# A decoder layer on eight cores: attention outputs of three head groups as 32-row blocks of four heads

## The chip, the cores and the metric

The kernel runs on 8 cores of one Trainium2 chip. The time is device microseconds of the slowest core, the median of several runs. Each core computes 128 of the 1024 output rows (batch 2, length 512) and needs nothing of the others: core c works on batch c // 4 with the sequence rolled so that its own 128 rows come first.

## The reference

```
x = x + attn(layernorm(x))      # 16 query heads, 4 key heads (groups of 4 query heads), head size 64, rope, ALiBi, softmax
x = x + xattn(layernorm(x), ctx) # 8 heads over 32 context positions, masked
x = x + ffn_block(layernorm(x))  # 16-head attention of head size 8, projection, then an expert MLP (8 experts, argmax gate)

out = einsum('bhqk,bhkd->bhqd', softmax(q k^T / 8 + slope * rel), v)   # first attention, per head
out = out.transpose(0, 2, 1, 3).reshape(b, l, H * HD) @ Wo
```

All is float32. The change is in the first attention: for each head, the product of the softmax numerators with v, the division by their sum, and the product with Wo.

## The kernel before

The first attention is computed transposed: keys on the 128 partitions, the 512 queries along the row. `PLAN`, built by `attention_plan`, is one list of entries; TensorE, VectorE, ScalarE and GpSimd each walk through the same list in the same order and execute the entries that are theirs (the `attention(e)` function of each engine), with semaphores between them. The list is made of 16 slots, one for each head v, and four positions t in each slot, one for each 128 keys. Below, "(6, 2)" is position 2 of slot 6. In each position:

- TensorE computes a matmul for row maxima, `("sq", n, t)` (L518), ahead of the scores by six entries, so that the maxima of head 6 are finished in slot 5; it goes to one of two banks `MAXB`, so that it waits for the VectorE maximum (L904) of two entries before. Then it computes two score matmuls, `("st", v, t)` (L546, L547), into one of two banks `STB`.
- VectorE reduces the maxima bank (L904). ScalarE takes the exponential of the scores into `probs` (L1183).
- At t = 3 four small matmuls (L532) turn the maxima of the next head into a row of `ROWB`, which ScalarE copies (L1177) into the score operand.
- GpSimd adds the four `probs` tiles of each head into `psums` (L1298).

The entries `put(slot, position, ...)` lay the rest between them. The projections `("proj", i, ..)` of the queries and keys of later groups (L493) are rotated by ScalarE copies (`swap`, L1147) and VectorE products with cosine and sine and a sum (L868, L880, L895); they are rounded and sent by DMA from the SP queue into the score operands.

For each pair p of heads, before: `("pv", p, t)` multiplies v (64 columns) with `probs` for each of two heads into rows 0 to 63 and 64 to 127 of `OUTB` (L554), two positions at a time, in slot 2p+3; ScalarE copies the bank to `otsb` (L1187). `("den", p)` (L576) sums `psums` over the partitions with a matrix of ones, in slot 2p+4; ScalarE copies it to `dsb` (L1193); VectorE takes the reciprocal in four pieces, one per position of the next slot (L916), and multiplies `otsb` by it (L924); `("wo", p)` (L585) multiplies with Wo, and VectorE adds the result to the residual `xres` (L931). `den`, `wo`, the projections, the two value projections `v` and the two preparations of the cross attention `prep` take turns in the two banks `MISC` (`TURNS`, `take`). The last two pairs have a schedule of their own at the end. The other parts, cross attention and the third sublayer (from about 137 us), are not touched.

`keep_warm` issues matmuls whose result is not used.

Of the kernel before, what the change touches and what calls it, by code (L numbers as in the profile page):

```python
# [53 lines left out]
EARLY = (1, 3)  # L54
# [9 lines left out]
def job_of(g, p):  # L64
    return JOBS.index(("q", g, p))

# [16 lines left out]
def attention_plan():  # L83
# [30 lines left out]
    for p in range(PAIRS - 2):  # L114
        v = 2 * p + 2
        put(v + 1, 0, ("pv", p, 0), ("pv", p, 1))
        put(v + 1, 2, ("pv", p, 2), ("pv", p, 3))
        put(v + 1, 3, ("pvout", p))
        put(v + 2, 0, ("den", p))
        put(v + 2, 2, ("denout", p))  # L120
        put(v + 2, 3, ("rc", p, 0))
        if v + 4 < H:
            for c in range(1, QT):
                put(v + 3, c - 1, ("rc", p, c))
            put(v + 3, 3, ("norm", p))
            put(v + 4, 1, ("wo", p))
            put(v + 4, 3, ("res", p))
        else:
            put(v + 3, 0, ("rc", p, 1), ("rc", p, 2), ("rc", p, 3), ("norm", p))
            put(v + 3, 2, ("wo", p))  # L130
            put(H, 0, ("res", p))

    p = PAIRS - 2
    put(H - 2, 3, ("pv", p, 0), ("pv", p, 1))
    put(H - 1, 1, ("pv", p, 2), ("pv", p, 3), ("pvout", p), ("den", p))
    put(H - 1, 2, *[("rc", p, c) for c in range(QT)], ("norm", p))
    put(H, 0, *[("pv", p + 1, t) for t in range(QT)], ("den", p + 1), ("wo", p), ("wo", p + 1, 0), ("wo", p + 1, 1))
    put(H, 1, ("pvout", p + 1), ("res", p), ("rc", p + 1), ("res", p + 1, 0), ("res", p + 1, 1))
    for v in range(H + 1):
# [9 lines left out]
        if v < H:  # L149
# [6 lines left out]
TURNS = [e for e in PLAN if e[0] in ("v", "prep") or e[0] == "proj" and e[1] not in EARLY or e[:1] + e[2:] == ("wo",)  # L156
         or e[0] == "den" and e[1] < PAIRS - 2]


def turn(e):  # L160

    return TURNS.index(e) % 2, TURNS.index(e) // 2


def frees(e):

    return sum(u[0] != "den" for u in TURNS[TURNS.index(e) % 2:TURNS.index(e) + 1:2])


def uses(bank):  # L170
    return sum(u[0] != "den" for u in TURNS[bank::2])

# [25 lines left out]
def decoder_kernel(nc, x, mask, first_w, rest_w, cos_sin, w_v, wo_att, aux_q, aux_k, prep_w, prep_ctx, bo_x, ln_cols, w_msa, w_mv, w_proj, split_cols, gate_w, gate_b, expert_id, w1, w2, out):  # L198
    ctx = ExitStack()
    with ctx:  # L200
# [40 lines left out]
        psums = sb("psums", [P, 4, L])  # L241
# [11 lines left out]
        keyw = sb("keyw", [P, XH * S2])  # L253
        valw = sb("valw", [P, 2, D])
# [16 lines left out]
        vall = psums[:].rearrange("p a l -> p (a l)").rearrange("p (t h c) -> p t h c", t=QT, h=MH)  # L271
# [22 lines left out]
        MAXB, STB, ROWB, OUTB, MISC = bank[0:2], bank[2:4], bank[4], bank[5], bank[6:8]  # L294

        def den_bank(p):
            return MISC[turn(("den", p))[0]] if p < PAIRS - 2 else ROWB
# [10 lines left out]
        a_misc = [sem(f"a_misc{n}") for n in range(2)]  # L308
        a_mfree = [sem(f"a_mfree{n}") for n in range(2)]
# [28 lines left out]

        def early_bank(i, turned):

            return STB[turned] if i == 1 else OUTB
# [30 lines left out]
        def _(sp):  # L372
# [42 lines left out]
            sp.dma_start(wos[:], wo_att).then_inc(s_wo, 16)  # L415
# [26 lines left out]
        def _(pe):  # L442
# [20 lines left out]
            def take(e):  # L463
                b, before = turn(e)
                if before:
                    last = TURNS[2 * (before - 1) + b]
                    if last[0] == "den":
                        pe.wait_ge(a_dens, last[1] + 1)
                    else:
                        pe.wait_ge(a_mfree[b], frees(last))  # L470
                return MISC[b]
# [6 lines left out]
            def attention(e):  # L478
# [3 lines left out]
                elif kind == "proj":  # L482
# [4 lines left out]
                    mb, done = (early_bank(i, turned), a_first) if i in EARLY else (take(e), a_misc[turn(e)[0]])  # L487
# [36 lines left out]
                elif kind == "m":  # L524
# [4 lines left out]
                    else:  # L529
                        pe.wait_ge(s_idnr, 1)  # L530
                    for t in range(QT):
                        ins = nc.tensor.matmul(ROWB[0:1, t * P:(t + 1) * P], mneg[:, n % 2, t:t + 1], idnr[:], start=True, stop=True)  # L532
                    ins.then_inc(a_m, 1)
                elif kind == "st":
# [12 lines left out]
                    nc.tensor.matmul(STB[t % 2][:], klohi[:, g, keys], qfull[:, u], start=False, stop=True).then_inc(a_st, 1)  # L547
                elif kind == "pv":
                    p, t = e[1:]
                    pe.wait_ge(a_exp, QT * (2 * p + 1) + t + 1)  # L550
                    if t == 0 and p >= 1:
                        pe.wait_ge(a_outs, p)
                    for j in range(2):
                        ins = nc.tensor.matmul(OUTB[HD * j:HD * j + HD, :], vst[:, t, p // 2], probs[:, (2 * p + j) % 4, t],  # L554
# [3 lines left out]
                elif kind == "den":  # L558
                    p = e[1]
                    pe.wait_ge(a_psum, 2 * p + 2)  # L560
                    if p < PAIRS - 2:
                        mb, done = take(e), a_misc[turn(e)[0]]
                    else:
                        mb, done = ROWB, a_den
                        pe.wait_ge(a_mrow, H)
                        if p == PAIRS - 1:
                            pe.wait_ge(a_rc, QT * p)
                    if p == PAIRS - 1:
                        for t in range(QT):
                            for j in range(2):  # L570
                                ins = nc.tensor.matmul(mb[:, 2 * t + j:2 * t + j + 1], psums[:, (2 * p + j) % 4, t * P:(t + 1) * P],
                                                       ones[:, 0:1], start=True, stop=True)
                        ins.then_inc(done, 1)
                        return
                    for j in range(2):
# [853 lines left out]
```

## Time and profile before

| | |
|---|---|
| median of 3 runs | 214.26 us (213.53 to 214.91) |
| profiled execution, span of the slowest core (7) | 212.8 us |
| spans of the eight cores | 208.1 to 212.8 us |
| TensorE busy | 194.8 us (92%) |
| VectorE busy | 153.8 us (72%) |
| ScalarE busy | 117.9 us (55%) |
| GpSimd busy | 103.4 us (49%) |

The profiled execution has no time of its own beside its span. The span goes from the first to the last instruction; the median of the runs is 1.5 us above it. Shares of the span mix the attention stage (to about 137 us) with stages that have other limits.

### The profile page before, as it was taken

How to read it: one execution, taken by the hardware profiler on the slowest of the kernel's cores; microseconds unless marked ns; L12 is line 12 of the kernel's file. 1: busy time of each engine (PE TensorE's matmuls, PEld its weight loads, DVE VectorE, ACT ScalarE, POOL GpSimd, SP SyncE). 2: the span in 40 equal slices, each digit the busy share in tenths (PEclk: the TensorE clock that was granted, in tenths of full speed). 3: DMA queues.
4: the chain of work that ended last, by engine and by line, in shares of the span. 5: the costliest groups of instructions: out<-in, count | busy, mean ns of one | idle time of the engine just before them, and what ended most of it. 6: DMA issues, size and time to landing. Idle time of an engine off the chain costs nothing. (4 is left out here: it accounts for less than half of the span.)

```text
span 212.8 us, 3465 instructions; the slowest of 8 cores (208.1 to 212.8 us)
## 1 busy us (share of the span) xinstructions
PE 194.8 (92%) x1269; PEld 125.8 (59%) x1269; DVE 153.8 (72%) x272; ACT 117.9 (55%) x208; POOL 103.4 (49%) x86
## 2 busy tenths in 40 slices
PE   8689889999999999999999999988985999987994
PEld 8556577644546436464465534858853454466994
DVE  2489855777799979989988788479699766126324
ACT  2379797798987696767563633803225256750020
POOL 7243666478369774857764658344089200001000
PEclk9879985999999999999999999999998579999999
DMA  5973357253006510604699300000000000000000
GB/s 85 293 180 76 80 118 173 76 115 72 12 0 150 118 32 12 142 3 98 165 245 383 149 2 0 3 0 0 3 0 0 0 3 0 3 0 0 3 2 12
DMA packets 8189, 14.94 MB, mean 70 GB/s; under 512 B 1931, under 2 KB 3083, under 8 KB 8012
## 3 DMA queue, kind: packets, MB, share of 16 engines
q1 hardware_dynamic: 8172, 14.72, 27.1%
q8 instruction: 10, 0.16, 0.3%
q14 instruction: 7, 0.06, 0.1%
HBM read 8.36 MB, written 0.07 MB: 40 GB/s over the span
## 5 line engine op out<-in xcount | busy, mean ns | idle before, releaser
L904 DVE TENSOR_REDUCE mneg<-bank 128x1 fp32r<-128x512 f32 x64 | 42.2, 672 | 11.1 <-PE bank L518 10.9
L1183 ACT ACTIVATE probs<-bank 128x512 f32<-128x512 f32 x64 | 38.1, 599 | 21.6 <-PE bank L547 20.7
L1298 POOL TENSOR_TENSOR psums<-psums,probs 128x512 f32<-128x512 f32 x32 | 43.5, 1359 | 11.7 <-ACT probs L1183 10.3
L546 PE MATMUL bank<-qaux,khaux 97*128 97x512 f32 x64 | 29.9, 467 | 2.0 <-ACT probs L1183 1.0
L554 PE MATMUL bank<-probs,vst 128*64 128x512 f32 x128 | 30.8, 604 | 0.0
L518 PE MATMUL bank<-khaux,qaux 96*128 96x512 f32 x64 | 26.5, 422 | 0.5 <-DVE mneg L904 0.3
L1298 POOL TENSOR_TENSOR psums<-probs 128x512 f32<-128x512 f32 x16 | 20.4, 1274 | 13.0 <-ACT probs L1183 13.0
L547 PE MATMUL bank<-qfull,klohi 128*128 128x512 f32 x64 | 26.0, 407 | 0.0
L608 PE MATMUL bank<-onesb 128*128 128x128 bf16 x336 | 24.7, 234 | 1.2 <-DVE onesb L814 1.1
L546 PEld LDWEIGHTS bank<-qaux,khaux 97*128 97x128 f32 x64 | 12.5, 195 | 20.3 <-issue 15.2
L608 PEld LDWEIGHTS bank<-onesb 128*128 128x128 bf16 x336 | 22.4, 107 | 3.1 <-DVE onesb L814 1.1
L916 DVE RECIPROCAL rden<-dsb 128x128 f32<-128x128 f32 x24 | 22.1, 932 | 0.9 <-ACT dsb L1193 0.9
L1147 ACT COPY rope_s<-bank 32x512 f32<-32x512 f32 x32 | 18.5, 578 | 3.5 <-PE bank L493 3.1
L554 PEld LDWEIGHTS bank<-probs,vst 128*64 128x64 f32 x128 | 7.8, 136 | 14.5 <-issue 11.5
L518 PEld LDWEIGHTS bank<-khaux,qaux 96*128 96x128 f32 x64 | 12.5, 196 | 5.8 <-DVE mneg L904 3.0
L1289 POOL TENSOR_TENSOR qlo<-qk,qhi 128x512 fp32r<-128x512 f32 x7 | 9.0, 1281 | 11.9 <-ACT qhi L1163 11.9
L1029 DVE TENSOR_REDUCE mmax<-bank 128x1 fp32r<-128x512 f32 x16 | 11.0, 690 | 5.1 <-PE bank L691 5.1
L691 PE MATMUL bank<-qfull 128*128 128x512 f32 x16 | 10.8, 696 | 3.0 <-DVE qfull L1024 1.3
L547 PEld LDWEIGHTS bank<-qfull,klohi 128*128 128x128 f32 x64 | 12.6, 197 | 1.0
L1336 POOL TENSOR_TENSOR rstd<-vareps,minus_half 128x1 f32<-128x1 f32 x1 | 0.6, 553 | 25.8 <-DVE vareps L1053 25.8
L1247 ACT ACTIVATE probs<-bank 128x512 f32<-128x512 f32 x16 | 9.5, 595 | 5.0 <-PE bank L708 4.9
L1177 ACT CAST qaux<-bank 1x512 fp32r<-1x512 f32 x16 | 9.2, 574 | 0.4
(194 smaller groups left out, 333.8 us busy)
## 6 DMA issues: line engine op xcount, KB each, us to landing
qfull<-qhi SPq DMA_DIRECT2D x16, 128.0 KB, 2.4
qfull<-qlo SPq DMA_DIRECT2D x16, 128.0 KB, 2.4
warena<-in_w SPq DMA_DIRECT2D x2, 1024.0 KB, 9.8
w2s<-in_w SPq DMA_DIRECT2D x1, 2048.0 KB, 16.3
qaux<-qhi SPq DMA_DIRECT2D x15, 128.0 KB, 2.3
cossin<-in_cos_sin SPq DMA_DIRECT2D x1, 512.0 KB, 6.9
warena<-in_rest_w SPq DMA_DIRECT2D x1, 512.0 KB, 8.1
prepw<-in_prep_w SPq DMA_DIRECT2D x1, 512.0 KB, 9.8
```

The source lines that it names most:

```text
L518: nc.tensor.matmul(MAXB[t % 2][:], qaux[0:MROW, u, t * P:(t + 1) * P], khaux[0:MROW, g], start=True, stop=True).then_inc(a_sq, 1)
L546: nc.tensor.matmul(STB[t % 2][:], khaux[0:MROW + 1, g, keys], qaux[0:MROW + 1, u], start=True, stop=False)
L547: nc.tensor.matmul(STB[t % 2][:], klohi[:, g, keys], qfull[:, u], start=False, stop=True).then_inc(a_st, 1)
L554: ins = nc.tensor.matmul(OUTB[HD * j:HD * j + HD, :], vst[:, t, p // 2], probs[:, (2 * p + j) % 4, t], start=(t == 0), stop=(t == QT - 1))
L608: nc.tensor.matmul(idle[:, 0:P], onesb[:], onesb[:], start=True, stop=True)
L691: nc.tensor.matmul(MAXB[n % 2][:], qblk[:, g, j], mk[:, g], start=True, stop=True).then_inc(m_sq, 1)
L904: nc.vector.tensor_reduce(mneg[:, n % 2, t:t + 1], MAXB[t % 2][:], AX.X, ALU.max, negate=True).then_inc(a_mx, 1)
L916: nc.vector.reciprocal(rden[:, cols], dsb[:, cols]).then_inc(a_rc, 1)
L1029: nc.vector.tensor_reduce(mmax[:, n:n + 1], MAXB[n % 2][:], AX.X, ALU.max, negate=True).then_inc(m_mx, 1)
L1147: ins = nc.scalar.copy(rope_s[dst, i % 2], mb[src, :])
L1183: nc.scalar.activation(probs[:, n % 4, t], STB[t % 2][:], ACT.Exp, scale=HD ** -0.5).then_inc(a_exp, 1)
L1298: ins = nc.gpsimd.tensor_tensor(sums, probs[:, n % 4, 0] if t == 1 else sums, probs[:, n % 4, t], ALU.add)
```

## The change

Query groups 0 to 2 (`GROUPS = KV - 1`) are treated four heads at a time; group 3 keeps the two-pair schedule, with new banks and places.

- **Outputs.** `("gpv", p, t)` issues four calls instead of two: the value columns 0 to 31 of each of the two heads go to a 32-row block of `LOWB` (bank 5) and the columns 32 to 63 to one of `HIGHB` (bank 6). Each bank holds one half of the value columns of four heads. No copy to `otsb` is made.
- **Denominator.** `("gden", g)` issues four 32-column products with ones, of four heads, into the four row blocks of `ROWB`, once per group. One ScalarE copy to `dsb` and four reciprocal pieces serve all four heads.
- **Scaling.** `("gnorm", g, part)` are three VectorE multiplications that read the output banks in PSUM directly: 128 rows of `LOWB`, then twice 64 rows of `HIGHB`, read from the other half of the partitions.
- **Output projection.** `("gwo", g)` has eight calls, accumulating the two halves; Wo's rows are laid out to match, by eight small transfers and one for group 3 in place of one transfer. One residual addition per group.
- **Banks.** `LOWB` and `HIGHB` are used early by `v`, `prep` and two of the first projections; all other projections and output projections use bank 7 alone. The second `v` now uses the same bank as the first. `psums` has five buffers instead of four (`RING`), and the cross attention's `keyw` and `valw` lie in `otsb`.
- **Places.** With s = 4g + 5 the group's entries lie in slots s-2 to s+3, as the diff shows. The projections of jobs 8 and 9 move from slots 7 and 9 to 8 and 10.

The diff, cut to its core:

```diff
@@ attention_plan
-    for i, v in zip(range(4, len(JOBS)), (1, 2, 4, 5, 7, 9)):
+    for i, v in zip(range(4, len(JOBS)), (1, 2, 4, 5, 8, 10)):
...
-    for p in range(PAIRS - 2):
-        v = 2 * p + 2
-        put(v + 1, 0, ("pv", p, 0), ("pv", p, 1))
-        put(v + 1, 2, ("pv", p, 2), ("pv", p, 3))
-        put(v + 1, 3, ("pvout", p))
-        put(v + 2, 0, ("den", p))
-        put(v + 2, 2, ("denout", p))
-        put(v + 2, 3, ("rc", p, 0))
-        if v + 4 < H:
-            for c in range(1, QT):
-                put(v + 3, c - 1, ("rc", p, c))
-            put(v + 3, 3, ("norm", p))
-            put(v + 4, 1, ("wo", p))
-            put(v + 4, 3, ("res", p))
...
+    for g in range(GROUPS):
+        s = G * g + 5
+        put(s - 2, 1, ("gpv", 2 * g, 0), ("gpv", 2 * g, 1))
+        put(s - 2, 3, ("gpv", 2 * g, 2), ("gpv", 2 * g, 3))
+        put(s, 0, ("gpv", 2 * g + 1, 0), ("gpv", 2 * g + 1, 1), ("gden", g))
+        put(s, 1, ("gdenout", g))
+        put(s, 2, ("gpv", 2 * g + 1, 2), ("gpv", 2 * g + 1, 3), ("grc", g, 0))
+        put(s, 3, ("grc", g, 1))
+        put(s + 1, 0, ("grc", g, 2))
+        put(s + 1, 1, ("grc", g, 3))
+        put(s + 1, 2, ("gnorm", g, 0))
+        put(s + 1, 3, ("gnorm", g, 1), ("gnorm", g, 2))
+        put(s + 2, 2, ("gwo", g))
+        put(s + 3, 0, ("gres", g))
 
     p = PAIRS - 2
-    put(H - 2, 3, ("pv", p, 0), ("pv", p, 1))
-    put(H - 1, 1, ("pv", p, 2), ("pv", p, 3), ("pvout", p), ("den", p))
-    put(H - 1, 2, *[("rc", p, c) for c in range(QT)], ("norm", p))
+    put(H - 1, 1, ("pv", p, 0), ("pv", p, 1))
+    put(H - 1, 3, ("pv", p, 2), ("pv", p, 3), ("den", p), *[("rc", p, c) for c in range(QT)], ("norm", p))
...
+BORROWED = {("proj", 0, 1): 1, ("proj", 2, 0): 2, ("v", 0): 1, ("v", 1): 1, ("prep", 0): 2, ("prep", 1): 1}
...
+        LOWB, HIGHB = bank[5], bank[6]
+        SPARE = (bank[7], LOWB, HIGHB)
@@ sync
-            sp.dma_start(wos[:], wo_att).then_inc(s_wo, 16)
+            for n in range(2):
+                for k in range(G):
+                    rows = slice(HD * (k % 2) + 32 * n, HD * (k % 2) + 32 * n + 32)
+                    sp.dma_start(wos[32 * k:32 * k + 32, n:2 * GROUPS:2], wo_att[rows, k // 2:2 * GROUPS:2]).then_inc(s_wo, 16)
+            sp.dma_start(wos[:, 2 * GROUPS:], wo_att[:, 2 * GROUPS:]).then_inc(s_wo, 16)
@@ tensor
+                elif kind == "gpv":
+                    p, t = e[1:]
+                    g, first = p // 2, 2 * (p % 2)
+                    pe.wait_ge(a_exp, QT * (2 * p + 1) + t + 1)
+                    if t == 0 and p == 0:
+                        for b in (1, 2):
+                            pe.wait_ge(a_mfree[b], len(TURNS[b]))
+                    elif t == 0 and p % 2 == 0:
+                        pe.wait_ge(a_norm, 3 * g)
+                    for n, out_bank in enumerate((LOWB, HIGHB)):
+                        for j in range(2):
+                            at = 32 * ((first + j + 2 * n) % G)
+                            ins = nc.tensor.matmul(out_bank[at:at + 32, :], vst[:, t, g, 32 * n:32 * n + 32], probs[:, (2 * p + j) % 4, t],
+                                                   start=(t == 0), stop=(t == QT - 1))
...
+                elif kind == "gden":
+                    g = e[1]
+                    pe.wait_ge(a_psum, G * g + G)
+                    pe.wait_ge(a_mrow, G * g + G + 2)
+                    for j in range(G):
+                        ins = nc.tensor.matmul(ROWB[32 * j:32 * j + 32, :], ones[:, 0:32], psums[:, (G * g + j) % RING], start=True, stop=True)
+                    ins.then_inc(a_den, 1)
+                elif kind == "gwo":
+                    g = e[1]
+                    pe.wait_ge(a_norm, 3 * g + 3)
+                    pe.wait_ge(s_wo, 16 * 9)
+                    mb = take(e)
+                    for t in range(QT):
+                        for n in range(2):
+                            ins = nc.tensor.matmul(mb[:, t * P:(t + 1) * P], onorm[:, n, t * P:(t + 1) * P], wos[:, 2 * g + n],
+                                                   start=(n == 0), stop=(n == 1))
@@ vector
+                elif kind == "gnorm":
+                    g, part = e[1:]
+                    dve.wait_ge(a_rc, QT * g + QT)
+                    dve.wait_ge(a_out, 2 * g + 2)
...
+                    if part == 0:
+                        ins = nc.vector.tensor_tensor(onorm[:, 0], LOWB[:], rden[:], ALU.mult)
+                    else:
+                        rows, held = (slice(0, HD), slice(HD, P)) if part == 1 else (slice(HD, P), slice(0, HD))
+                        ins = nc.vector.tensor_tensor(onorm[rows, 1], HIGHB[held, :], rden[rows], ALU.mult)
+                    ins.then_inc(a_norm, 1)
@@ gpsimd
-                    n, sums = e[1], psums[:, e[1] % 4]
+                    n, sums = e[1], psums[:, e[1] % RING]
+                    if n >= RING:
+                        pool.wait_ge(a_den, (n - RING) // G + 1)
```

## Rows read from the trace of the kernel before

**Rows 1.** List of the cores: us from first to last instruction, mean granted clock.

```profile
core 0: 208.1 us, clock 0.984
...
core 7: 212.8 us, clock 0.952
```

**Rows 2.** Busy time by stretch, core 7: length, engines' busy us (instructions), PEclk, DMA share, GB/s.

```profile
43.02:129.09 86.07, 85.02 (x399) 45.23 (x400) 75.72 (x103) 60.10 (x106) 58.37 (x45) 1.00 0.40 105
```

**Rows 3.** Timeline of TensorE, 65 to 73 us: start, length, instruction, count, idle before.

```profile
65.09 1.08 PE L576 MATMUL bank<-psums,ones 128*64 128x512 f32 x4
66.10 0.51 PE L546 MATMUL bank<-qaux,khaux 97*128 97x512 f32 x1
...
66.68 0.39 PE L518 MATMUL bank<-khaux,qaux 96*128 96x512 f32 x1
66.91 1.05 PE L585 MATMUL bank<-wos,onorm 128*128 128x128 f32 x8
67.72 0.48 PE L546 MATMUL bank<-qaux,khaux 97*128 97x512 f32 x1
...
70.42 0.50 PE L518 MATMUL bank<-khaux,qaux 96*128 96x512 f32 x1 [0.29 <-DVE mneg L904]
70.85 1.94 PE L554 MATMUL bank<-probs,vst 128*64 128x512 f32 x8
72.72 0.50 PE L546 MATMUL bank<-qaux,khaux 97*128 97x512 f32 x1
```

**Rows 4.** Timeline of VectorE, 66 to 73 us.

```profile
66.89 1.17 DVE L880 TENSOR_TENSOR rope_s<-rope_s,cossin 128x512 f32<-128x512 f32 x1
67.99 0.68 DVE L904 TENSOR_REDUCE mneg<-bank 128x1 fp32r<-128x512 f32 x1
68.59 1.17 DVE L895 TENSOR_TENSOR qk<-rope_c,rope_s 128x512 f32<-128x512 f32 x1
69.69 1.27 DVE L904 TENSOR_REDUCE mneg<-bank 128x1 fp32r<-128x512 f32 x2
70.88 0.67 DVE L931 TENSOR_TENSOR xres<-bank,xres 128x512 f32<-128x512 f32 x1
71.48 0.94 DVE L916 RECIPROCAL rden<-dsb 128x128 f32<-128x128 f32 x1
72.34 0.62 DVE L904 TENSOR_REDUCE mneg<-bank 128x1 fp32r<-128x512 f32 x1
```

**Rows 5.** Groups by line, whole span: busy us, mean ns; idle before and releaser.

```profile
L916 DVE RECIPROCAL rden<-dsb 128x128 f32<-128x128 f32 x24 | 22.1, 932 | 0.9 <-ACT dsb L1193 0.9
...
L924 DVE TENSOR_TENSOR onorm<-otsb,rden 128x512 f32<-128x512 f32 x7 | 8.7, 1240 | 0.1
```

**Rows 6.** Timeline of TensorE at the third sublayer's outputs (32-column blocks).

```profile
181.31 0.43 PE L716 MATMUL bank<-probs,psums 128*32 128x128 f32 x8
181.67 0.49 PE L708 MATMUL bank<-qfull 128*128 128x512 f32 x1
```

**Rows 7.** Timeline of ScalarE near the value projections' copies.

```profile
25.14 0.58 ACT L1173 COPY vst<-bank 128x512 f32<-128x512 f32 x1
...
26.92 0.60 ACT L1183 ACTIVATE probs<-bank 128x512 f32<-128x512 f32 x1
```

**Rows 8.** Timeline of the SP queue: the weights of the output projection and the next issue.

```profile
35.20 0.57 SPq L415 DMA_DIRECT2D wos<-in_wo_att  x1
43.50 1.54 SPq L404 DMA_DIRECT2D qaux<-qhi  x2
```

**Rows 9.** Timeline of TensorE's weight loads: the last denominators.

```profile
132.99 1.86 PEld L571 LDWEIGHTS bank<-ones,psums 128*128 128x128 f32 x16 [0.81 <-POOL psums L1298]
```

**Rows 10.** Busy time by stretch, core 7, columns as in rows 2.

```profile
24.00:28.00 4.00, 3.18 (x17) 2.21 (x16) 1.98 (x4) 3.80 (x7) 1.69 (x2) 1.00 0.49 113
...
32.00:36.00 4.00, 4.00 (x12) 2.83 (x11) 1.83 (x4) 2.79 (x5) 2.40 (x3) 0.50 0.76 175
...
160.00:165.00 5.00, 2.41 (x11) 1.62 (x10) 4.78 (x5) 2.38 (x4) 5.00 (x3) 0.81 0.00 0
```

More of the change, by code:

```diff
@@ L65, in job_of @@
     return JOBS.index(("q", g, p))
+GROUPS = KV - 1
+RING = 5
 AHEAD = 2
@@ L155, with spare_bank @@
 PLAN = attention_plan()
-TURNS = [e for e in PLAN if e[0] in ("v", "prep") or e[0] == "proj" and e[1] not in EARLY or e[:1] + e[2:] == ("wo",)
-         or e[0] == "den" and e[1] < PAIRS - 2]
+BORROWED = {("proj", 0, 1): 1, ("proj", 2, 0): 2, ("v", 0): 1, ("v", 1): 1, ("prep", 0): 2, ("prep", 1): 1}
+def spare_bank(e):
+    if e in BORROWED:
+        return BORROWED[e]
+    return 0 if e[0] in ("proj", "gwo") and e[:2] != ("proj", 1) or e[:1] + e[2:] == ("wo",) else None
+TURNS = [[e for e in PLAN if spare_bank(e) == b] for b in range(3)]
 def turn(e):
-    return TURNS.index(e) % 2, TURNS.index(e) // 2
+    return spare_bank(e), TURNS[spare_bank(e)].index(e)
 def frees(e):
-    return sum(u[0] != "den" for u in TURNS[TURNS.index(e) % 2:TURNS.index(e) + 1:2])
-def uses(bank):
-    return sum(u[0] != "den" for u in TURNS[bank::2])
+    return turn(e)[1] + 1
 def inner_plan():
@@ L307, in decoder_kernel @@
         a_whi, a_wlo = sem("a_whi"), sem("a_wlo")
-        a_misc = [sem(f"a_misc{n}") for n in range(2)]
-        a_mfree = [sem(f"a_mfree{n}") for n in range(2)]
+        a_misc = [sem(f"a_misc{n}") for n in range(3)]
+        a_mfree = [sem(f"a_mfree{n}") for n in range(3)]
         a_first, a_swap, a_cos, a_sin, a_psin, a_qdirect = (sem(f"a_{n}") for n in ("first", "swap", "cos", "sin", "psin", "qdirect"))
@@ L465, in take @@
                 if before:
[L466 to L471, printed above, removed]
+                    pe.wait_ge(a_mfree[b], before)
+                return SPARE[b]
             def operands(n):
@@ L530, in attention @@
                         pe.wait_ge(s_idnr, 1)
+                    if n >= 6 and n % G == 2:
+                        pe.wait_ge(a_dens, n // G)
                     for t in range(QT):
@@ L550, in attention @@
                     pe.wait_ge(a_exp, QT * (2 * p + 1) + t + 1)
-                    if t == 0 and p >= 1:
-                        pe.wait_ge(a_outs, p)
+                    if t == 0:
+                        pe.wait_ge(a_norm, 3 * GROUPS)
                     for j in range(2):
-                        ins = nc.tensor.matmul(OUTB[HD * j:HD * j + HD, :], vst[:, t, p // 2], probs[:, (2 * p + j) % 4, t],
+                        ins = nc.tensor.matmul((LOWB, HIGHB)[p % 2][HD * j:HD * j + HD, :], vst[:, t, p // 2], probs[:, (2 * p + j) % 4, t],
                                                start=(t == 0), stop=(t == QT - 1))
@@ L560, in attention @@
                     pe.wait_ge(a_psum, 2 * p + 2)
[L561 to L567, printed above, removed]
+                    pe.wait_ge(a_mrow, H)
                     if p == PAIRS - 1:
+                        pe.wait_ge(a_rc, QT * (GROUPS + 1))
                         for t in range(QT):
                             for j in range(2):
-                                ins = nc.tensor.matmul(mb[:, 2 * t + j:2 * t + j + 1], psums[:, (2 * p + j) % 4, t * P:(t + 1) * P],
+                                ins = nc.tensor.matmul(ROWB[:, 2 * t + j:2 * t + j + 1], psums[:, (2 * p + j) % RING, t * P:(t + 1) * P],
                                                        ones[:, 0:1], start=True, stop=True)
-                        ins.then_inc(done, 1)
-                        return
-                    for j in range(2):
-                        ins = nc.tensor.matmul(mb[HD * j:HD * j + HD, :], ones[:], psums[:, (2 * p + j) % 4], start=True, stop=True)
-                    ins.then_inc(done, 1)
+                    else:
+                        for j in range(2):
+                            ins = nc.tensor.matmul(ROWB[HD * j:HD * j + HD, :], ones[:], psums[:, (2 * p + j) % RING], start=True, stop=True)
+                    ins.then_inc(a_den, 1)
                 elif kind == "wo":
@@ L592, in attention @@
                         else:
-                            for n in range(2):
-                                pe.wait_ge(a_mfree[n], uses(n))
+                            pe.wait_ge(a_norm, 3 * GROUPS + 1)
                         for t in range(2 * e[2], 2 * e[2] + 2):
@@ L597, in attention @@
                                 rows = slice(HD * j, HD * j + HD)
-                                ins = nc.tensor.matmul((MAXB, MISC)[e[2]][j][:, t * P:(t + 1) * P], otsb[rows, p % 2, t * P:(t + 1) * P],
+                                ins = nc.tensor.matmul((MAXB, (LOWB, HIGHB))[e[2]][j][:, t * P:(t + 1) * P], otsb[rows, p % 2, t * P:(t + 1) * P],
                                                        wos[rows, p], start=True, stop=True)
@@ L658, in cross @@
                     pe.wait_ge(a_lastres, 2)
+                    pe.wait_ge(a_mfree[0], len(TURNS[0]))
                     for t in tiles:
```

139 lines of the change are left out of this document (76 added, 63 removed).

## The prediction

> **What bounds the kernel now.** I read the list of the cores first, then the busy time of the attention stage on the slowest core, then TensorE's and VectorE's instructions in order of time. The slowest core took 212.8 us, core 0, with fewer stretches at a lower clock, 208.1 [rows 1]. From the third head's first score matmul to the last score matmul (43.0 to 129.1 us) TensorE is busy 85.0 of 86.1 us, VectorE 75.7, ScalarE 60.1, GpSimd 58.4 [rows 2]. So TensorE sets this stage, but only because the plan spreads VectorE's work: VectorE is second by ten microseconds, and it is an engine that executes strictly in plan order.
>
> In the timeline a 512-column fp32r matmul takes 0.23 us from start to start, so one of a head's four positions (a maximum matmul and two score matmuls) costs TensorE 0.70 us; an output block of a pair (two positions' worth) 1.87; a pair's denominator 1.01, and the two matmuls behind it 0.58 instead of 0.47, together 1.12; an output projection 0.81 [rows 3]. On VectorE, start to start: a row maximum 0.60, or 0.54 behind a reciprocal, a quarter of the reciprocals 0.86, the sine product 1.10, the rotary sum 1.10, an addition that reads PSUM 0.60 [rows 4]. The maximum matmul at 70.42 started when the reduction that frees its bank ended; that reduction is the one two positions earlier in the plan [rows 3, 4]. This is the link that matters: TensorE can lead VectorE by two positions and no more.
>
> **The change, part by part.**
> VectorE, three groups: 24 reciprocals become 12, and 12 x 0.93 = 11.2 us go; the six multiplications at 1.24 (two SBUF operands) become nine that read PSUM [rows 5], which I take at the 0.60 of the PSUM addition [rows 4]; three additions go, 1.8. Together about 15 us less, and ScalarE loses nine 0.6 us copies. None of that was on the path; TensorE's work was.
>
> TensorE: six denominators (6 x 1.12 = 6.7 us) become three of four blocks. An output step of a pair issues four 32-column calls where it issued two of 64. Whether four blocks run at once is seen at the later stage's outputs: eight instructions of 128x32 occupy 0.36 us to the next matmul [rows 6], while eight full-width ones of the same 128 columns take 0.81 [rows 3]. With a fixed part of about 0.1 us in the 0.36 this is close to four at once; so outputs stay at 1.87 per block and a group's denominator costs 0.9 right behind an output block. Saved: 6.7 - 2.7 = 4.0 us. The output projection keeps its matmul count. The bounds: nothing more saved, to two blocks at once only, where twelve output blocks cost 1.87 more each (22 us). I take four, the nearest row. The Trainium skill (TensorE: Matmul & The Clock Gate, Part 3) lists three column tiles at 2.38 times one and four row tiles at 3.07; at 3.07 for four column tiles eight 0.43 us instructions would take 1.12 us, estimated, in place of 0.94, and the 24 output steps would cost 4.4 us more. The trace's 0.36 us neither confirms nor excludes that.
>
> Where the work now lies. Before, each odd slot had output blocks and each even slot a denominator and a projection, and VectorE's reciprocals came one per position beside the output blocks. Now, for s = 4g+5, the even slot s+1 has no denominator and no projection of the outputs: TensorE needs 4 x 0.70 + 0.25 = 3.06 us in it. VectorE needs there, in slot 6: four maxima 2.3, sine 1.1, sum 0.9 (0.6 to 1.1), two reciprocals 1.7, three multiplications 1.8: 7.8 us. And the next group's first output block, at position 1 of slot s+2, waits for the third multiplication, for it overwrites both banks.
> - Group 0, counted from the end of the output block in slot 5: VectorE starts the next maximum 1.0 us later, then maximum, cosine, reciprocal (2.05) and slot 6 (7.8): free at 10.85. TensorE needs 5.5 us for its work up to that block. Stall 5.4.
> - Group 1 (slot 10, one cosine, no sine or sum, three projection matmuls, 0.71, on TensorE), counted from the slot's start: VectorE still has 0.95 of the reciprocal before it, then 2.3 + 1.7 + 0.6 + 1.8 = 7.3, TensorE 4.7. Stall 2.6.
> - Group 2 (slot 14, maxima end early): VectorE 0.95 + 1.15 + 1.7 + 1.8 = 5.6, TensorE 3.05. Stall 2.55.
> Slots 4, 8 and 12 lose their denominators as cover while ScalarE's rotary copies stay: 0.3 to 0.5 each, 1.1 together. Sum of stalls 11.7; of the 1.05 us idle today [rows 2] I count 0.7 as gone.
>
> Edits of the banks: the second value projection now waits for the copy of the first, which ended at 25.72, and no longer runs ahead of it. The exponential that needs the score matmuls behind it started at 26.92 anyway, since ScalarE was at its rotary copies [rows 7]; with 0.7 for the projection, 0.6 for the score matmuls and 0.2 to the start it comes at 27.3: 0.4 us. The output weights come by nine transfers in place of one. At 0.57 us an issue the SP queue is held from 35.2 to 40.3; its next entry was issued at 43.5 [rows 8], which covers it, and at worst, with the cover gone, a queue operand is 5 us late. The fifth partial-sum buffer and the scratch of the cross attention in the output tile cost nothing: their waits point to work a slot back. At the end, the last pair's reciprocals (3.4 us) lie beside 3.7 us of output matmuls, and the last denominators waited for GpSimd's sum at 132.99 [rows 9], whose order is unchanged: nothing.
>
> The clock. In 24 to 28 us TensorE was busy 3.18 of 4 us, and in 32 to 36 it ran at 1.2 GHz (granted 0.50); in 160 to 165 it was busy 2.41 of 5 and the mean clock there is already 0.81 [rows 10]. In slot 6 it would now be busy about half the time over 9 us, and its next 9 us are output blocks and the projection, all its own. So I count one more stretch at half clock. Its price: cores 7 and 0 differ by 4.7 us with two stretches' difference [rows 1], so 2.35 for one; 4.7 where TensorE has nothing to wait for. I take 3.5. Bounds: none, to three stretches of 4.7.
>
> **Sum.** +11.7 - 4.0 - 0.7 + 0.4 + 3.5 = +10.9 us. Against the profiled 212.8 that is 223.7; the span is 1.5 below the median of the runs, and on the median 214.26 it gives 225.2.
>
> **Rivals.**
> 1. The stalls without another fall of the clock (+7.4, 221.7). For it: the clock stayed full through all of 43 to 129 [rows 2], and core 0's mean of 0.984 leaves room for little more than one fall [rows 1].
> 2. It gets faster. Place: the multiplications at the end of slots 6, 10 and 14. If VectorE reaches them before TensorE reaches the next group's output block, TensorE keeps its full rate and only the 4.0 + 0.7 count, less 0.4: -4.3, 210.0. It decides from the point where VectorE's slot 6 takes under about 3 us plus the two positions of lead; the price of each microsecond above is one. For it: VectorE does 15 us less in all. Against: the row of 70.42, where 6 us of VectorE work in a slot already stopped TensorE by 0.45.
> 3. The stalls are about half of what I count and balance the saving (no change): the reductions or the sine product run at 0.54 and 0.60 each time because GpSimd is idle beside them.
> 4. Four blocks pack only partly (up to 22 us), or the nine multiplications take 1.24 each as today's do (9 x 0.64 = 5.8): 231 to 247. By the skill's factor alone it would be 229.6, estimated.
>
> **Chances.** Forecast 0.47 (its own range 221 to 231), rival 1 0.24, rival 2 0.13, rival 3 0.10, rival 4 0.06. The likeliest gives 225.2. The range of 8 in 10 leaves out rival 2, most of rival 4 and the forecast's far end with three falls: 212.5 to 231. One per cent (2.1 us) is about what a measurement here tells from none. Faster 0.13; same 0.10; slower 0.77.
>
> **What would show it.** TensorE's matmul for the row maximum, or the first output call of a group, idle before it and released by VectorE, at heads 6, 10 and 14, about 5, 3 and 3 us in all; VectorE without a gap in slot 6; the granted clock at 0.5 behind slot 6. Outputs of one block at 1.87 us would show four at once; 3.7 would show two. I am wrong if TensorE stays busy 98% of this stage: then the step of the two-position lead, or the VectorE sum of slot 6, fell.

## The result, and the profile after

The changed kernel takes 231.21 us (median; 229.33 to 233.12), the kernel before 214.58 on the same chip (213.53 to 215.2): 1.077 times, interval 1.071 to 1.083. That is 16.6 us more, where 10.9 were forecast; the direction was right, and the time lies 0.2 us above the top of the range. The profiled execution of the changed kernel is a slow one (233.12 us, core 3 with more time at the lower clock than any other), so I read the waits on core 4, and the clock on a fast execution of the same kernel (the first experiment).

The page of the changed kernel, its head and TensorE's group of output instructions (columns as in [rows 5]):

```profile
span 231.3 us, 3641 instructions; the slowest of 8 cores (223.8 to 231.3 us)
...
PE 200.4 (87%) x1365; PEld 124.6 (54%) x1365; DVE 141.6 (61%) x260; ACT 112.9 (49%) x198; POOL 102.9 (45%) x86
...
L560 PE MATMUL bank<-probs,vst 128*32 128x512 f32 x192 | 28.1, 711 | 0.9 <-DVE onorm L952 0.9
```

VectorE has lost work, as intended: its share is 61%. TensorE's instructions went from 1269 to 1365 and it still sets the stage, but it is no longer busy all the time. Busy time on core 4, from the fourth head's first score matmul to the last one, then slot 6 from the end of its first maximum matmul to the next group's first output block (columns as in [rows 2]):

```profile
44.56:141.84 97.28, 86.88 (x491) 44.29 (x491) 59.58 (x85) 52.90 (x91) 57.50 (x45) 0.95 0.33 90
67.16:76.40 9.24, 4.95 (x19) 2.73 (x20) 9.15 (x14) 5.63 (x10) 7.40 (x6) 1.00 0.58 132
```

Against [rows 2] TensorE falls from 99% to 89% busy, and in slot 6 VectorE is busy 9.15 of 9.24 us while TensorE has work for 4.95. TensorE's timeline on core 4, the rows where it waited and those that time its new work (columns as in [rows 3]):

```profile
44.56 0.76 PE L546 MATMUL bank<-qaux,khaux 97*128 97x512 f32 x1 [1.99 <-ACT qaux L1232]
...
63.35 1.92 PE L560 MATMUL bank<-probs,vst 128*32 128x512 f32 x16
65.21 0.50 PE L546 MATMUL bank<-qaux,khaux 97*128 97x512 f32 x1
...
68.23 0.47 PE L546 MATMUL bank<-qaux,khaux 97*128 97x512 f32 x1 [1.07 <-ACT qaux L1232]
...
71.68 0.50 PE L516 MATMUL bank<-khaux,qaux 96*128 96x512 f32 x1 [1.33 <-DVE mneg L933]
...
73.68 0.50 PE L516 MATMUL bank<-khaux,qaux 96*128 96x512 f32 x1 [0.74 <-DVE mneg L933]
...
76.40 1.92 PE L560 MATMUL bank<-probs,vst 128*32 128x512 f32 x16 [1.04 <-DVE onorm L952]
...
86.30 0.47 PE L491 MATMUL bank<-xhi,wlo 128*128 128x512 f32 x1 [0.90 <-DVE xres L959]
...
91.81 1.04 PE L569 MATMUL bank<-psums,ones 128*32 128x512 f32 x8
92.78 0.50 PE L546 MATMUL bank<-qaux,khaux 97*128 97x512 f32 x1
...
104.31 0.47 PE L546 MATMUL bank<-qaux,khaux 97*128 97x512 f32 x1 [1.50 <-ACT qaux L1232]
...
105.51 3.48 PE L560 MATMUL bank<-probs,vst 128*32 128x512 f32 x16 [0.27 <-DVE onorm L952]
...
132.70 1.68 PE L587 MATMUL bank<-probs,vst 128*64 128x512 f32 x4 [1.30 <-DVE onorm L952]
```

Read the brackets. At 71.68 and 73.68 the maximum matmul waits for a row maximum (the lead of two positions), at 76.40, 105.51 and 132.70 the outputs wait for the multiplications that read both banks. All of these were forecast. The 1.99 at 44.56 and the 0.90 at 86.30 were not. The 1.07 at 68.23 and the 1.50 at 104.31 lie in stretches that the forecast gave to VectorE alone, and ScalarE's row of maxima ends them. The block at 105.51 takes 3.48 us where those at 63.35 and 76.40 take 1.92: it ran at 1.2 GHz. VectorE on core 4 in slot 6, without a gap:

```profile
70.14 0.94 DVE L940 RECIPROCAL rden<-dsb 128x128 f32<-128x128 f32 x1
71.01 0.62 DVE L933 TENSOR_REDUCE mneg<-bank 128x1 fp32r<-128x512 f32 x1
71.55 0.67 DVE L924 TENSOR_TENSOR qk<-rope_c,rope_s 128x512 f32<-128x512 f32 x1
72.14 0.94 DVE L940 RECIPROCAL rden<-dsb 128x128 f32<-128x128 f32 x1
73.01 0.62 DVE L933 TENSOR_REDUCE mneg<-bank 128x1 fp32r<-128x512 f32 x1
73.55 0.67 DVE L949 TENSOR_TENSOR onorm<-bank,rden 128x512 f32<-128x512 f32 x1
74.14 0.67 DVE L933 TENSOR_REDUCE mneg<-bank 128x1 fp32r<-128x512 f32 x1
74.85 1.41 DVE L952 TENSOR_TENSOR onorm<-bank,rden 64x512 f32<-64x512 f32 x2
```

A multiplication from PSUM takes 0.59 us to the next start (73.55 to 74.14); the third multiplication ends at 76.26 and the block starts 0.14 later.

A measure that the experiments need: the **lost clock** of a core, the sum over five-microsecond stretches, up to the last score matmul, of length times (1 minus granted clock), of the stretches below 0.97. Beside it I give the **stage**, the time from the first score matmul of the attention to the last. In the kernel before, core 0 loses 0 and its stage is 103.5 us; core 7, the slowest, loses 3.4, and its stage is 105.5.

### The profile page after: what moved, and what is told of

The parts are those of the page before. It is cut to its first block and busy times, and to the rows that moved or that the text cites. A ratio compares the mean times of both kernels' runs of the same rounds, so it can differ in the third digit from the quotient of the medians.

```text
span 231.3 us, 3641 instructions; the slowest of 8 cores (223.8 to 231.3 us)
## 1 busy us (share of the span) xinstructions
PE 200.4 (87%) x1365; PEld 124.6 (54%) x1365; DVE 141.6 (61%) x260; ACT 112.9 (49%) x198; POOL 102.9 (45%) x86
## 5 line engine op out<-in xcount | busy, mean ns | idle before, releaser
L933 DVE TENSOR_REDUCE mneg<-bank 128x1 fp32r<-128x512 f32 x64 | 42.9, 680 | 32.5 <-PE bank L516 31.9
L1355 POOL TENSOR_TENSOR psums<-psums,probs 128x512 f32<-128x512 f32 x32 | 43.0, 1342 | 14.7 <-ACT probs L1238 13.3
L546 PE MATMUL bank<-qaux,khaux 97*128 97x512 f32 x64 | 30.8, 481 | 7.2 <-ACT qaux L1232 4.5
L516 PE MATMUL bank<-khaux,qaux 96*128 96x512 f32 x64 | 27.0, 431 | 2.3 <-DVE mneg L933 2.1
L560 PE MATMUL bank<-probs,vst 128*32 128x512 f32 x192 | 28.1, 711 | 0.9 <-DVE onorm L952 0.9
L547 PE MATMUL bank<-qfull,klohi 128*128 128x512 f32 x64 | 26.6, 415 | 0.0
L560 PEld LDWEIGHTS bank<-probs,vst 128*32 128x32 f32 x192 | 5.7, 121 | 14.3 <-issue 9.5
L1083 DVE TENSOR_REDUCE mmax<-bank 128x1 fp32r<-128x512 f32 x16 | 10.9, 690 | 3.2 <-PE bank L718 2.9
L718 PE MATMUL bank<-qfull 128*128 128x512 f32 x16 | 9.3, 591 | 3.3 <-DVE qfull L1078 1.3
L940 DVE RECIPROCAL rden<-dsb 128x128 f32<-128x128 f32 x12 | 11.3, 942 | 0.4 <-ACT dsb L1248 0.4
L587 PE MATMUL bank<-probs,vst 128*64 128x512 f32 x32 | 9.2, 715 | 1.3 <-DVE onorm L952 1.3
## 6 DMA issues: line engine op xcount, KB each, us to landing
prepw<-in_prep_w SPq DMA_DIRECT2D x1, 512.0 KB, 11.9
```

Of the source, the lines that this page charges most:

```text
L516: nc.tensor.matmul(MAXB[t % 2][:], qaux[0:MROW, u, t * P:(t + 1) * P], khaux[0:MROW, g], start=True, stop=True).then_inc(a_sq, 1)
L546: nc.tensor.matmul(STB[t % 2][:], khaux[0:MROW + 1, g, keys], qaux[0:MROW + 1, u], start=True, stop=False)
L560: ins = nc.tensor.matmul(out_bank[at:at + 32, :], vst[:, t, g, 32 * n:32 * n + 32], probs[:, (2 * p + j) % 4, t], start=(t == 0), stop=(t ...
L933: nc.vector.tensor_reduce(mneg[:, n % 2, t:t + 1], MAXB[t % 2][:], AX.X, ALU.max, negate=True).then_inc(a_mx, 1)
L940: nc.vector.reciprocal(rden[:, cols], dsb[:, cols]).then_inc(a_rc, 1)
L1083: nc.vector.tensor_reduce(mmax[:, n:n + 1], MAXB[n % 2][:], AX.X, ALU.max, negate=True).then_inc(m_mx, 1)
```

## The experiments

Each was timed in three rounds against the kernel before. The last two columns are of the slowest core of its profiled execution, in us.

| kernel | ratio to before | interval | lost clock | stage |
|---|---|---|---|---|
| before | 1 | | 3.4 | 105.5 |
| control (the changed kernel) | 1.076 | 1.064 to 1.088 | 10.2 | 121.9 |
| fewrc | 1.038 | 1.030 to 1.046 | 3.5 | 112.9 |
| slot3 | 1.060 | 1.052 to 1.068 | 8.3 | 119.2 |
| warmfill | 1.071 | 1.062 to 1.079 | 3.3 | 120.1 |
| warmfill2 | 1.050 | 1.042 to 1.059 | 3.4 | 116.5 |
| lateout | 1.066 | 1.055 to 1.077 | 10.2 | 120.1 |
| vbank | 1.079 | 1.065 to 1.092 | 11.9 | 124.1 |
| spread | 1.046 | 1.040 to 1.053 | 8.4 | 115.8 |
| spread2 | 1.037 | 1.030 to 1.044 | 5.1 | 112.2 |
| spread3 | 1.046 | 1.040 to 1.053 | 8.5 | 113.8 |
| spread4 | 1.029 | 1.022 to 1.036 | 3.4 | 111.8 |
| spread4w | 1.029 | 1.020 to 1.039 | 3.4 | 112.4 |

The theory (A): TensorE waits for VectorE at the end of each group, and it falls to half clock behind such waits. The rival (B): VectorE's sum in slots 6, 10 and 14 is not what costs, and the time goes elsewhere, above all into the new form of the instructions (32-column blocks, reads of PSUM), wherever they are placed.

**control**, the changed kernel once more.

> The changed kernel again, as the reference for the runs beside it: 231 us, ratio 1.077 to the kernel before. Both theories: the same. It shows how far one call differs from another.

229.74 us against 214.41. Four stretches of core 2, the slowest (columns as in [rows 2]):

```profile
45.00:55.00 10.00, 8.65 (x48) 3.67 (x49) 5.50 (x8) 5.29 (x10) 6.98 (x6) 0.83 0.52 113
75.00:85.00 10.00, 8.76 (x41) 4.72 (x42) 5.09 (x8) 2.65 (x5) 6.17 (x5) 0.66 0.34 79
105.00:115.00 10.00, 7.99 (x44) 3.96 (x42) 7.39 (x12) 5.12 (x9) 4.17 (x4) 0.83 0.01 2
130.00:140.00 10.00, 8.05 (x27) 3.14 (x26) 6.18 (x9) 4.86 (x9) 6.39 (x5) 0.83 0.70 267
```

The clock falls four times between 43 and 145 us, each time right behind one of the waits above, in the output blocks that follow; before it was 1.00 from 43 to 129 [rows 2]. The eight cores of this one execution have the same program and waits and differ in their falls: core 1 loses 3.4 us of clock and its stage is 116.5, core 3 loses 5.1 (118.9), core 7 6.8 (120.0), core 2 10.2 (121.9). Between cores 1 and 2 a microsecond of lost clock costs the stage 0.79 (5.4 by 6.8), and at none lost the stage would be 113.8. The rate is rough: a line through all eight cores gives 0.75 and 114.8.

The 113.8 can be had another way. For each slot (from a head's first score matmul to the next head's) I took the cores whose clock stayed full in it, in this execution and in that of the result. The medians add up to 113.7 us, and to 103.3 in the kernel before; slot 3 rests on one core alone, slots 11 and 15 on three. In slot 11 those three cores take 9.33 to 9.34 us and the thirteen others, with 1.7 us of clock lost, 10.8 to 11.0. A fall inside a stretch that another engine holds costs nothing: on core 2 the last 10.1 us before group 1's first output block, with 1.6 us of clock lost in them, are no longer than on the cores at full clock. That splits the loss: 10.3 us (113.8 less core 0's 103.5) are there with no fall at all, and the falls add to it.

**fewrc** leaves out three of the four reciprocals of each group (the tile that they would fill holds ones from the start), and so 0.87 us of VectorE nine times.

```
-        put(s, 3, ("grc", g, 1))
-        put(s + 1, 0, ("grc", g, 2))
-        put(s + 1, 1, ("grc", g, 3))
```

> Leaves out three of the four reciprocal pieces of each of the three groups (the denominators of three quarters of the queries stay 1). Theory A (VectorE's backlog at the end of a group holds TensorE): 2.6 us of VectorE work go from each of three places, of which group 0 has 5.7 us of stall, group 1 3.0 and group 2 3.05; so 7.5 us less, and the fall of the clock behind at least one of them goes too (2 us each): 220 to 224 us. Theory B (the 32-column output blocks or their two banks cost TensorE more than the 64-column ones, and VectorE only waits beside it): unchanged within 1 us, 230 to 232.

222.2 us, within A's 220 to 224; all the blocks and PSUM reads are still there, so B falls. In slot 6 two waits are left, on core 3:

```profile
73.93 0.47 PE L543 MATMUL bank<-qaux,khaux 97*128 97x512 f32 x1 [0.69 <-ACT qaux L1229]
...
75.47 1.92 PE L557 MATMUL bank<-probs,vst 128*32 128x512 f32 x16 [0.59 <-DVE onorm L949]
```

The block behind them takes 1.92 us: full clock. At the same lost clock (3.4 us) the stage is 112.5 on core 1 here and 116.5 on control's core 1, so 4.0 us are waits; the remaining 4 of the 8.1 us (by the ratios) come, by subtraction, from falls that no longer happen. VectorE's work was paid twice here, but A had expected 7.5 us of waits and at least one fall of 2 us, so its sum met the time by luck. The three places did not gain alike, though 2.6 us of VectorE's work left each: group 0's stretch is 2.4 us shorter, group 2's 1.5, group 1's only 0.1. In slot 10 of core 3, with VectorE (DVE) now idle before its maxima, ScalarE still has the copies of a projection and an exponential ahead of the row of maxima:

```profile
99.76 0.69 DVE L930 TENSOR_REDUCE mneg<-bank 128x1 fp32r<-128x512 f32 x1 [0.71 <-PE bank L513]
...
100.91 1.17 ACT L1196 COPY rope_s<-bank 32x512 f32<-32x512 f32 x2
102.10 0.60 ACT L1235 ACTIVATE probs<-bank 128x512 f32<-128x512 f32 x1
102.72 0.57 ACT L1229 CAST qaux<-bank 1x512 fp32r<-1x512 f32 x1
...
103.40 0.47 PE L543 MATMUL bank<-qaux,khaux 97*128 97x512 f32 x1 [1.48 <-ACT qaux L1229]
```

So at the end of group 1 two engines hold TensorE for nearly the same time, and with VectorE's 2.6 us gone ScalarE's copies still hold it. No run here takes these copies away alone.

**slot3** moves the first two output blocks of group 0 one position earlier.

```
-        put(s - 2, 1, ("gpv", 2 * g, 0), ("gpv", 2 * g, 1))
-        put(s - 2, 3, ("gpv", 2 * g, 2), ("gpv", 2 * g, 3))
+        put(s - 2, 0 if g == 0 else 1, ("gpv", 2 * g, 0), ("gpv", 2 * g, 1))
+        put(s - 2, 2 if g == 0 else 3, ("gpv", 2 * g, 2), ("gpv", 2 * g, 3))
```

> The first pair's output blocks go back from positions 1 and 3 to positions 0 and 2 of slot 3, where they were before the change. Theory A with lost cover (the block at position 0 hid ScalarE's copy of the maxima row): the wait of 2.0 us before the first scores of slot 3 goes, and the clock's fall in slot 3 with it (about 2 us): 226.5 to 229.5. If that wait only moves to the next position: 231.

227.06, 1.6 points less than control. As expected. The wait that it takes away is the one at slot 3; ScalarE on core 4 of the changed kernel shows what it was:

```profile
41.44 0.61 ACT L1218 CAST qhi<-qk 128x512 fp32r<-128x512 f32 x1
42.07 1.17 ACT L1199 COPY rope_s<-bank 32x512 f32<-32x512 f32 x2
43.26 0.60 ACT L1238 ACTIVATE probs<-bank 128x512 f32<-128x512 f32 x1
43.88 0.57 ACT L1232 CAST qaux<-bank 1x512 fp32r<-1x512 f32 x1
```

The row of maxima for the next head (`qaux`, 43.88) is queued behind the projection's copies and an exponential. Before, an output block lay over this. With the block back at position 0 the wait is gone, and the clock stays up (core 2 of slot3, busy 9.28 of 10 us in this stretch):

```profile
40.00:50.00 10.00, 9.28 (x59) 4.30 (x57) 7.07 (x12) 8.58 (x15) 7.97 (x7) 1.00 0.56 121
```

**warmfill** puts 208 unused 128-column matmuls into bank 7 at the waits, to keep TensorE busy without touching any wait of the kernel's own. They themselves wait until bank 7 is free.

```
+    for slot, at, times in ((3, 0, 36), (6, 0, 12), (6, 1, 20), (6, 2, 24), (6, 3, 24), (7, 0, 16), (10, 0, 8), (11, 0, 16),
+                            (14, 2, 8), (14, 3, 20), (15, 0, 24)):
+        put(slot, at, ("warm", slot, at, times))
```

> Adds matmuls whose result is not used (208 of 128 columns, into bank 7 while it is free) just ahead of TensorE's waits in slots 3, 6, 7, 10, 11, 14 and 15, so that TensorE is busy where it was idle. If the falls of the clock in the attention stage cost 1.3 to 2 us each, four of them on the slowest core: 223 to 226 us. If the falls cost nothing because TensorE would wait anyway: 231, or up to 233 as the added matmuls delay others.

229.09: inconclusive as a time, between the two cases expected. The falls behind slots 6, 10 and 14 are gone, but the matmuls outlasted the waits: at 3.3 us lost the stage is 120.1, and 116.5 on control's core 1 at 3.4. In slot 3 they waited 1.51 us for bank 7 on core 1, and the clock fell there as before. **warmfill2** has about half as many, 24 of them in slot 3, into bank 6.

> As warmfill, with about half as many unused matmuls (118), in slot 3 into bank 6, so that they fill the waits and do not outlast them. If the falls of the clock behind the waits cost the slowest core 6 to 9 us in this stage: 221 to 225 us, with the granted clock at 1.00 from slot 4 to the end of the stage. If they cost nothing: 229 to 231.

224.99, as expected of falls that cost: 2.6 points (5.5 us) less than control, for work that computes nothing. One part was not met: the clock still fell between 100 and 110 us on cores 0, 1 and 7. At 3.4 us of lost clock the stage is 116.5, the very time of control's core 1 at 3.4: the matmuls lie in the waits and the gain is the clock's alone. Slots 6 and 7 of core 4, where it was 0.66 in control:

```profile
70.00:80.00 10.00, 9.00 (x79) 6.29 (x77) 7.01 (x11) 3.48 (x6) 6.54 (x6) 1.00 0.35 80
```

**lateout** moves the last output block of each group from slot s to the first position of slot s+1, so that TensorE has something to do there.

```
-        put(s, 2, ("gpv", 2 * g + 1, 2), ("gpv", 2 * g + 1, 3), ("grc", g, 0))
+        put(s, 2, ("grc", g, 0))
+        put(s + 1, 0, ("gpv", 2 * g + 1, 2), ("gpv", 2 * g + 1, 3))
```

> The second output block of a group's second pair moves from position 2 of slot s to position 0 of slot s+1 (slots 6, 10, 14), where TensorE had little of its own. Theory A: TensorE waits at the end of each group for a fixed amount of VectorE work, so 2.07 us of its own work put into that stretch cost nothing and shorten slot s by as much, three times 2.07 = 6 us, a little less where VectorE then waits in slot s: 224 to 227 us, and 1 to 3 us more if it is idle too briefly for the clock to fall. Theory B (the blocks themselves are dear): their number is the same, 230 to 231.

228.05: one point less than control, with intervals that overlap, and between what A and B expected. The row-of-maxima wait ahead of slot 6 is covered, but VectorE's 9 us of slot 6 are the same, so TensorE stops at the same two maximum matmuls (1.35 and 0.76 on core 3), and the clock falls as before. Moving only TensorE's work doesn't do it.

**vbank** gives the second value projection bank 6 again.

> The second value projection goes to bank 6, the preparations to bank 5, so that it no longer waits 1.54 us for the copy of the first. If that wait matters as I counted: 0.4 us less, within the noise, 229.3 to 230.5. If the early idleness of TensorE sets off the clock's fall in 28 to 36 us on most cores: 1.5 to 2.5 us less, 227.5 to 228.5.

231.53, above both cases expected: no gain in the time. The slots show one: on cores at full clock, slots 0 and 1 take 13.3 to 13.5 us here (two cores), 13.4 to 14.0 in the kernel before, and 13.7 to 14.5 in the changed kernel (medians 13.4, 13.5 and 14.1). So the wait for the first projection's copy, which I had priced at 0.4 us, costs about 0.7 us. The time hides it, as the slowest core lost 11.9 us of clock. The early fall doesn't hang on the wait: six cores still lose clock here, mostly between 30 and 40 us.

**spread** places a group's entries anew: output blocks at (s-1, 0) and (s+1, 0), a reciprocal in each of four positions, the three multiplications at (s+1, 2), (s+1, 3), (s+2, 0), the output projection at (s+2, 3).

> The changed kernel with its group entries in other places: one output block in each slot (positions 0 or 2), the three multiplications over positions 2 and 3 of slot s+1 and 0 of slot s+2, output projection at position 3 of slot s+2; the end of pair 6 one position earlier. Theory A: VectorE's 6.6 us in slot 6 stand against 5.1 of TensorE and the next group's outputs come later, so nearly all of the 11.7 us of stalls at the groups' ends, the 2.0 at slot 3 and the falls of the clock go; what is left are waits of 1 to 1.5 us for ScalarE's maxima row at the slots without a block at position 0 (7, 11, 15): 213 to 217 us. Theory B: 228 to 231. The saving of 4 us of TensorE's denominators by itself would give 210.

223.89: 3 points better than control, and again between the two. The placement was the cause of part of the loss, but slot 6 still holds the sine and the sum of a projection, and two maximum matmuls still wait there. **spread2** moves one projection from slot 5 to slot 6 and puts the last block at position 1.

> As spread, and the second query projection of group 2 (job 7) starts in slot 6 in place of slot 5, so that its sine and sum leave slot 6 for slot 7; the projections of slots 6 and 10 stand at position 0 and the output block of these slots at position 1. VectorE in slot 6: 5.8 us against 6.0 of TensorE. Theory A (what is left in spread are 1.3 + 0.8 + 0.6 us of waits for VectorE in slot 6, 1.5 for ScalarE's maxima row at slot 11, 0.7 for the multiplication, and two falls of the clock at about 3 us each): most of it goes, 212 to 216 us. If the clock's fall does not hang on these waits: 218 to 220. Theory B: as spread, 224.

220.44: 0.4 us above the higher of A's two cases (218 to 220), so A's 212 to 216 was missed; the falls near 70 and 100 us stayed on most cores. **spread3** swaps those two positions (block first, projection second).

> As spread2, but the projection stays at position 1 and the output block at position 0 of slots 6 and 10. It keeps ScalarE's rotary copies late in the slot: the wait of 1.5 us for the maxima row before slots 7 and 11 stays, and perhaps a fall of the clock behind it: 2 to 5 us more than spread2, 215 to 220 us.

222.78: 2.3 us more than spread2, within the difference expected (as a time it is above the 215 to 220), and the lost clock is back at 8.5. What is left in spread2, core 0, per group:

```profile
69.88 0.47 PE L549 MATMUL bank<-qaux,khaux 97*128 97x512 f32 x1 [1.23 <-ACT qaux L1235]
73.37 1.92 PE L563 MATMUL bank<-probs,vst 128*32 128x512 f32 x16 [1.81 <-DVE onorm L955]
```

**spread4** puts the next group's first block one position later, so that it doesn't meet the multiplication.

```
-        put(s - 2, 0 if g == 0 else 2, ("gpv", 2 * g, 0), ("gpv", 2 * g, 1))
-        put(s - 1, 0, ("gpv", 2 * g, 2), ("gpv", 2 * g, 3))
+        put(s - 2, 0 if g == 0 else 3, ("gpv", 2 * g, 0), ("gpv", 2 * g, 1))
+        put(s - 1, 0 if g == 0 else 1, ("gpv", 2 * g, 2), ("gpv", 2 * g, 3))
```

> Compared with spread2 (ratio 1.0373): the first two output blocks of groups 1 and 2 stand one position later, so that they no longer wait for the third scaling (1.82 us each in spread2). If those waits are what is left of the loss beside the clock, the two go away (3.6 us less, 216 to 218 us). If the falls of the clock near 70 and 100 us follow the wait for the row of maxima ahead of slots 7 and 11 rather than these, they stay, and the time is 218 to 220 us.

220.83 us, above both cases expected, and 1.029 times before; against spread2's 1.037 the intervals overlap. Neither expectation was met in its mechanism either: the wait didn't go away, it changed its name (core 0):

```profile
68.18 0.47 PE L549 MATMUL bank<-qaux,khaux 97*128 97x512 f32 x1 [1.23 <-ACT qaux L1235]
72.32 0.50 PE L519 MATMUL bank<-khaux,qaux 96*128 96x512 f32 x1 [2.00 <-DVE mneg L936]
```

2.00 us for a row maximum in place of 1.81 for the multiplication. VectorE is behind by about the same sum, and TensorE stops where it next needs VectorE. The wait for ScalarE's row of maxima (1.23) is as long as before, too. **spread4w** adds 28 unused matmuls ahead of slots 7 and 11.

> spread4 with 28 unused matmuls beside the waits ahead of slots 7 and 11. If the remaining falls of the clock cost 2 us each, this is 1 to 4 us less than spread4 and the clock stays at 1.00; if the matmuls only add their own time (28 of 0.22 us, less what the waits cover), it is 2 to 4 us more.

221.15: no difference, against both cases expected. Its core 7 loses no clock, and its stage is 110.5; spread4's core 7 loses 1.7, and its stage is 110.2. So the matmuls added what they saved; those ahead of slot 7 waited 1.63 us for bank 7 themselves. By 0.79, spread4 without a fall would be at 108.9, still 5.4 us over the 103.5 of before: its waits alone keep it behind. The sum of its slots at full clock, 108.8, says the same. No version tried beats the kernel before.

## Why the prediction was wrong by its size

Point by point, in the order of its steps.

**The stalls at the group ends: right in length, in part by luck.** From the end of the block in slot 5 to the next group's block, 65.21 to 76.40, are 11.2 us (10.85 forecast); group 1, 97.80 to 105.51, 7.7 (7.3); group 2, 126.59 to 132.70, 6.1 (5.6). Stalls of 5.7, 3.0 and 3.05 for 5.4, 2.6 and 2.55. For group 0, and for most of group 2, the lead of two positions and VectorE's sum carried this: fewrc took 2.4 and 1.5 us away there. For group 1 it took 0.1. The step that failed is "VectorE still has 0.95 of the reciprocal before it, then ..." as the whole of slot 10: ScalarE's rotary copies hold that slot as long as VectorE does, and the 7.7 that met the forecast's 7.3 does not confirm it.

**The packing and the denominators: right.** Sixteen 32-column instructions take 1.86 us (63.35 to 65.21), a block's price before [rows 3], so rival 4 falls; a group's denominator 0.97 (0.9), three of them in place of six of 1.12: 3.8 us saved. Within a block four instructions start within 0.02 us, the next four 0.41 to 0.43 us later; full-width ones of 128 columns come every 0.10 us [rows 3], which makes 0.4 for 512. So all four ran at the price of one. The Trainium skill (TensorE: Matmul & The Clock Gate, Part 3) lists 3.07 times for four row tiles; these four column tiles gave the full four, and none of the 4.4 us estimated by that factor was found.

**The multiplications: right** at 0.59 (0.60). **The wait of the second value projection: about right**; 0.4 us forecast, about 0.7 by the slots of vbank.

**The cover of ScalarE's copies: wrong, and the largest miss of one term.** The step "Slots 4, 8 and 12 lose their denominators as cover" counted 1.1 us. It followed the denominators and overlooked that the change also moves group 0's first output block off position 0 of slot 3, where it covered the row of maxima: 2.0 us there, and 0.6 ahead of it. It also overlooked that a projection waits in single bank 7 for the group's residual addition (0.9 at 86.30). On core 4 the waits of this kind, outside the group ends and from slot 2 on, are 0.57, 1.99, 0.59, 0.90 and 0.28 us, of which 0.49 was there before: 3.8 us new, where the term had 1.1. slot3 confirms the largest with its fall: 1.6 points.

**The clock: mis-sized.** The term was "one more stretch at half clock", 3.5 us. For its place it was right: between 75 and 85 us control's core 2 loses 3.4 us. But the same cause stands behind slots 3, 10 and 14. The slowest core's lost clock rose from 3.4 to 10.2, which at 0.79 is 5.4 us, and to 13.4 on core 3 of the result's execution. I had set three falls as a bound and taken one; my own sum had three waits of over 2.5 us, and I let only the longest bring a fall.

The account on the slowest core, control against before: the stage went from 105.5 to 121.9, 16.4 us. 10.3 of them are there without a fall (7.4 in the forecast: its sum less the clock). The other 6.1 are the clock's (3.5 in the forecast): the falls cost 8.1 us on control's core 2 (121.9 less 113.8) and 2.0 on core 7 of the kernel before (105.5 less 103.5, less than 0.79 for each of its 3.4 lost, hence 6.1 and not 5.4). The forecast was for the whole time, and behind the stage control's core 2 was 1.8 us shorter (82.1 against 83.9 us), with fewer stretches at the lower clock; so the spans differ by 14.9.

The single terms don't close. As measured they are 11.75 for the stalls, 3.8 for the cover, 0.7 for the value projection, less 3.8 for the denominators and the 0.7 of old idle time: 11.75, where the slots give 10.3 to 10.4. The stretches at the group ends are not what blurs it, for groups 1 and 2 take 7.7 and 6.1 us on every core of both executions. The 1.4 us stay open.

Rival 1, the stalls without a fall, fails with the rows of control; rivals 2 and 3 with TensorE's 89%. That a better placement gets back more than half (spread4, 1.029 against 1.076) was no part of the forecast. What stays open is why spread2 and spread3, with so small a difference in order, lose 5.1 and 8.5 us of clock.

## What to carry to other kernels

When a change takes work from the second engine, ask where the rest of it now bunches: VectorE did 12 us less here, and the kernel lost 16, for the most part since a plan with two positions of lead needs VectorE's sum level over the slots, not small over all. Look for a second engine that waits just behind the first: taking VectorE's work out of slot 10 gained 0.1 us, since ScalarE was as late. Where the bound engine comes to wait some microseconds at several places, price a clock fall behind each of them, not behind the longest: here the falls added 6.1 us to the 10.3 that the stage lost without them. For each block that is moved, list what it covered at its old place, whatever the change is about.

## What the runs showed of the hardware

- With equal program and waits, the eight cores of one execution lost between 3.4 and 10.2 us of clock in the stage (control). One lost microsecond cost the stage 0.79 between the two extremes, nearly one in slot 11 (1.6 us for 1.7), and nothing where another engine held the stretch.
- 118 unused matmuls of 128 columns, placed at waits, made the kernel 5.5 us faster than the same kernel without them (warmfill2, 1.050 against 1.076); with 208 almost nothing of it was left (warmfill, 1.071).
- A block of sixteen 32-column instructions takes 1.92 us at 2.4 GHz and 3.48 to 3.64 where the clock fell to 1.2 GHz (3.48 on core 4 above, 3.64 in spread3), so nearly twice as long.
